# The expert bias b2 added by VectorE for six of eight experts, in place of PE products

**Profile.** How to read it: one execution, slowest core, us unless ns; L and a number is a source line. 1 busy time by engine, 2 the same in 40 slices (tenths; PEclk the granted TensorE clock), 3 DMA queues, 4 the chain that set the end, 5 groups by cost and what they waited for, 6 DMA issues and landing times.

```text
span 536.4 us, 8504 instructions
## 1 busy us (share of the span) xinstructions
PE 488.2 (91%) x3147; PEld 413.3 (77%) x3147; DVE 401.2 (75%) x710; ACT 291.3 (54%) x565; POOL 224.2 (42%) x182
## 2 busy tenths in 40 slices
PE   4879889999999999999888927999999999999990
PEld 3667668888888888888777825798998989899880
DVE  5788786889988988872477724736887878788984
ACT  2647675454554554554344322829476584948620
POOL 6748821789534443344026570000405041331544
PEclk9989989999999999999899778999999999999996
DMA  8700028000000000000535434340427071534111
GB/s 222 149 2 1 1 78 239 1 1 1 0 1 1 1 1 1 2 0 1 176 98 143 120 84 161 119 158 0 144 79 206 16 235 43 177 111 125 26 27 21
DMA packets 33920, 39.86 MB, mean 74 GB/s; under 512 B 9643, under 2 KB 29372, under 8 KB 33878
## 3 DMA queue, kind: packets, MB, share of 16 engines
q1 hardware_dynamic: 23558, 32.54, 20.6%
q0 software_dynamic: 9744, 6.24, 4.8%
q10 hardware_dynamic: 576, 0.52, 0.4%
HBM read 25.76 MB, written 15.00 MB: 76 GB/s over the span
## 4 chain that ended last, share of the span: by engine, by line
PE 75%; DVE 10%; issue 4%; ACT 4%; DMA 4%; POOL 2%; POOLq 0%; SPq 0%; DVEq 0%; ACTq 0%
PE PS L955 28%; PE PS L909 7%; PE PS L1138 5%; PE PS L1140 5%; PE PS L1139 5%; PE PS L1124 4%; PE PS L1126 4%; PE PS L1125 4%; PE PS L889 2%; DMA XY<-in_x 1%; PE PS L1107 1%; PE PS L885 1%; PE PS L992 1%; PE PS L886 1%; DVE hid_lo L1577 1%
## 5 line engine op out<-in xcount | busy, mean ns | idle before, releaser
L955 PE MATMUL PS<-YS,A 125*125 125x512 f32 x625 | 160.2, 404 | 1.4 <-ACT A L668 1.4
L668 ACT ACTIVATE A<-PS 125x500 fp32r<-125x500 f32 (+1 forms) x175 | 90.1, 596 | 81.1 <-PE PS L909 81.0
L955 PEld LDWEIGHTS PS<-YS,A 125*125 125x125 f32 x625 | 112.6, 188 | 26.5 <-ACT A L668 1.9
L602 POOL DMA_INDIRECT out<-yb,tok_i x32 | 51.3, 1602 | 159.0 <-issue 89.4
L1138 PE MATMUL PS<-w_hi,hid_hi 128*123 128x256 f32 x256 | 73.0, 285 | 0.0
L1140 PE MATMUL PS<-w_hi,hid_lo 128*123 128x256 f32 x256 | 71.9, 281 | 0.0
L1139 PE MATMUL PS<-w_lo,hid_hi 128*123 128x256 f32 x256 | 71.8, 280 | 0.0
L1577 DVE TENSOR_TENSOR hid_lo<-hid,hid_hi 128x492 fp32r<-128x492 f32 x64 | 42.8, 669 | 36.2 <-ACT hid_hi L797 36.0
L792 ACT ACTIVATE hid<-PS,b1c 128x492 f32<-128x492 f32 x64 | 42.9, 670 | 48.9 <-PE PS L1126 47.1
L557 POOL TENSOR_TENSOR acc<-acc,dev 125x512 f32<-125x512 f32 x23 | 37.1, 1615 | 69.3 <-ACT dev L707 69.1
L1313 DVE TENSOR_TENSOR OHV<-vT,lane_v 128x3150 bf16<-128x3150 bf16 x25 | 64.6, 2583 | 0.0
(11 more groups left out here) (213 smaller groups left out, 848.1 us busy)
## 6 DMA issues: line engine op xcount, KB each, us to landing
raw<-in_L_ffn_w SPq DMA_DIRECT2D x16, 1024.0 KB, 8.0
dispatched_rows<-empty SPq DMA_DIRECT2D x8, 469.0 KB
G<-dispatched_rows SPq DMA_DIRECT2D x8, 469.0 KB
XY<-in_x SPq DMA_DIRECT2D x5, 560.0 KB
out<-XY SPq DMA_DIRECT2D x5, 448.0 KB
out<-yb,tok_i POOLq DMA_INDIRECT x32, 6.4
dispatched_rows<-XY,slot_i POOLq DMA_INDIRECT x25, 4.0
dispatched_rows<-empty SPq DMA_DIRECT2D x8, 46.1 KB
```

What stands on the lines that cost most here:

```text
L602: pool.indirect_dma_start(out=out, out_offset=bass.IndirectOffsetOnAxis(ap=tok_i[:, e % 2, j:j + 1], axis=0), in_=yb[:, e % 2, j, :], in_o ...
L668: act.activation(A[(t + 1) % 2][:, :, c[0] * CN:(c[0] + n) * CN].rearrange("p q (c w) -> p c q w", w=CN), PS[0:NP, count_bank(t, s), 0:n * ...
L955: mm = pe.matmul(o, A[(t + 1) % 2][:, q, :], YS[:, q].rearrange("p c d -> p (c d)"), start=(i == 0), stop=(i == NT - 1))
```

**Old kernel.**

| | us |
|---|---|
| three executions | 538.57, 539.86, 536.46 |
| median | 538.57 |
| profiled execution, its time / its span | 538.17 / 536.4 |
| PE busy | 488.2 (91%) |
| weight load of PE busy | 413.3 (77%) |
| VectorE (DVE) busy | 401.2 (75%) |
| ScalarE (ACT) busy | 291.3 (54%) |
| GpSimd (POOL) busy | 224.2 (42%) |

**Reference program.**

```python
T, D = 3125, 256;  E = 8;  F = 1024
C = max(1, math.ceil(CAPACITY_FACTOR * T / E))
x = h.reshape(T, D)
logits = x @ gate_w + gate_b
probs = jax.nn.softmax(logits, axis=-1)
idx = jnp.argmax(probs, axis=-1)
prb = jnp.take_along_axis(probs, idx[:, None], axis=1)[:, 0]
...
hmid = jax.nn.relu(jnp.einsum('ecd,edf->ecf', buf, w1) + b1[:, None, :])
ybuf = jnp.einsum('ecf,efd->ecd', hmid, w2) + b2[:, None, :]
y_tok = ybuf[idx, pos_g] * (prb * kept)[:, None]
...
y = jnp.nan_to_num(y, nan=0.0, posinf=10000.0, neginf=-10000.0)
...
x = x + y
```

**Change tried.** For experts 0 to 5 the four bias products are left out; the first product of each PSUM bank opens it in their place. The six rows of b2 are broadcast once to all partitions by two transfers, behind the first weights, into memory that is free then. Before the replacement of not-a-numbers VectorE adds b2 times the probability to each of the four blocks, with one wait after the fourth. Experts 6 and 7 stay as they are.

```diff
+    BIAS_BY_DVE = NX - 2
...
+        b2_rows = p.place("b2_rows", [SP4, BIAS_BY_DVE, D])
...
             sp.wait_ge(sums_done, 1)
             weights(0, True)
+            for a, z in split(SP4, SSPLIT):
+                sp.dma_start(b2_rows[a:z], b2[0:BIAS_BY_DVE].unsqueeze(0).to_broadcast([z - a, BIAS_BY_DVE, D])
+                             ).then_inc(b2_rows_ld, 16)
...
+            def opens(e, j, f):
+
+                return e < BIAS_BY_DVE and j % 2 == 0 and f == 0
+
             def add_hidden(e, j, f):
...
-                pe.matmul(o, hid_hi[:, f, cols], h[:, f], start=False, stop=False, skip_group_check=True)
+                pe.matmul(o, hid_hi[:, f, cols], h[:, f], start=opens(e, j, f), stop=False, skip_group_check=True)
...
                 for j in range(4):
-                    bias_row(e, j)
+                    if e >= BIAS_BY_DVE:
+                        bias_row(e, j)
...
+            def add_b2(e, j):
+                ins = dve.scalar_tensor_tensor(out=yb[:, e % 2, j], in0=b2_rows[:, e], scalar=prb[:, e % 2, j:j + 1],
+                                               in1=yb[:, e % 2, j], op0=ALU.mult, op1=ALU.add)
+                if j == 3:
+                    then(ins)
+
             def finish(e, j0, j1):
                 dve.wait_ge(y_copied, 4 * e + j1)
+                if e < BIAS_BY_DVE:
+                    dve.wait_ge(b2_rows_ld, 32)
+                    for j in range(j0, j1):
+                        add_b2(e, j)
                 not_above(e, j0, j1)
```

More of the change, by code:

```diff
@@ L190, in gnn_then_moe @@
         acc = p.place("acc", [NP, 2, D])
+        p = Part("f", "f")
+        b2_rows = p.place("b2_rows", [SP4, BIAS_BY_DVE, D])
         p = Part("a", "oh")
@@ L347, in gnn_then_moe @@
         exped, probs_ready = sem("exped"), sem("probs_ready")
+        b2_rows_ld = sem("b2_rows_ld")
         ffn_done, y_copied, y_ready, finish_step = (
```

**Outcome.** Run time stayed within half a per cent, down by 0.38%.

The changed kernel took 535.35 us (median of 20 runs, 533.09 to 538.2) against 536.97 us before (median of 20). The ratio is 0.9962 with a 95% interval of 0.9948 to 0.9976, so 1.3 to 2.8 us were gained, of 3.1 us forecast. The medians lie 1.6 us apart.

The account below looks back on a forecast made before the run. PE was taken to bound the kernel from about 360 us to the last expert. From 538.6 us, 3.1 us were subtracted for removed products, with additions hidden and broadcast 0 to 0.5 us: 535.5 us, range 533.4 to 538.2.

Parts of the forecast that it names:

- the start of the sum: Time of the whole kernel before the change, from which the forecast subtracted its gain: 538.6 us.
- PE bounds the kernel in the experts: From about 360 us to the last expert PE sets the time, busy 25.00 of 25.00 us between 390 and 415.
- The worth of the products: Four bias products removed from PE give back 0.48 to 0.66 us an expert, 2.9 to 3.9 us for six.
- VectorE's additions would be free: Before the next expert's first hid_lo: about 1.5 us added, 0.90 us idle, 0.6 us delay left, kept from PE.
- The broadcast: One write of 0.76 MB of b2 to all partitions, some 6 us on a queue, counted as 0 to 0.5 us.
- The rows and the scatter move without harm: In the experts, the scatter and the loading of later rows move by 1.5 us; no cost was counted.
- The work after the last product untouched: At the kernel's end nothing changes, as experts 6 and 7 keep their products.
- The strongest way to a slower kernel: VectorE's 1.5 us reaches PE in six experts through late hid_lo or rows: 9 us cost, 545 us; slower by over 1%: 0.04.

**Why the prediction was right, and what in it was wrong.**

The forecast of 535.5 us, with no change beyond 1%, stood (535.35 us measured), but that it came so close is luck. The four bias products of an expert were worth more than forecast (5.1 us in place of 3.4), VectorE's additions, taken as free, gave back 3.6 us, and the start of the sum, 538.57 us as the median of three executions, lay 1.6 us above the median of twenty. The gain itself was 1.6 us in the medians, of 3.1 us forecast.

**The main cause of the measured outcome.** Removing four bias products from PE is worth 0.85 us in each of six experts, about 5 us. With them removed and VectorE's additions left out too, the trace is 5.08 us shorter from the second expert on, and the kernel took 529.54 us, 0.9874 of before. The additions put 1.67 us per expert in front of VectorE's first low part of the next hidden layer (`hid_lo`). PE turns the rows of the next expert once an expert, and from one such turning to the next its pace can be read. In five experts the additions make PE wait for ScalarE's relu, and give back about 0.7 us each, 3.5 us; with 0.2 us behind them it is 3.6 us in all. The distance from one turning to the next fell only from 23.67 and 23.82 to 23.56 and 23.62 us, where PE alone would have taken 22.84 and 22.94. What is left is 1.4 us in the trace from the second expert on, and 1.6 us (1.3 to 2.8) in the medians.

**PE bounds the kernel in the experts: right.** Before, PE ran without a gap from 366 to 487 us, and the chain of waits ran through it alone. In the Trainium skill, Perfetto Trace Analysis, section Identifying the Most-Contended Engine, matmul busy time is called a poor measure of how close a kernel is to its limit, and the share of the window in which weights are loaded a better one; from 390 to 415 us that share was 22.76 of 25 us, and the trace agrees: with PE's bias products gone and nothing added to VectorE, five experts became shorter by 4.2 us, from 118.64 to 114.42.

**The worth of the products: wrong, too small.** The prediction took 0.48 to 0.66 us an expert: four times the 0.12 us of a plain product, up to what the chain of waits shows for the four, of which it held a part to be passed on to the next product. The distance that holds the group shrank by 0.83 us: 1.59 us from the turning's start to the first product on w2 before, 0.76 us after. Nothing was passed on: the 0.65 us of the chain went in full, and the turning in front of the group got shorter as well, from 0.94 to 0.76 us to the next group's start. The weight load shows it: it stood idle 0.16 us before the first bias product, and not before the first product on w2 after the change. A group costs the distance between its neighbours without it, not what the chain writes beside it. A product with only 40 rows is no cheaper in loading its weights: 180 ns against 183 ns for 128 rows, both with 123 columns. The Trainium skill says so too (TensorE: Matmul & The Clock Gate, section LDWEIGHTS): the load's time goes by the columns of the stationary operand and not by its rows.

**VectorE's additions would be free: wrong in the changed kernel, right in the old one.** The prediction had their size (1.5 us, 1.67 measured), and set it against the 0.90 us that VectorE stood idle before the first hid_lo. It said that the rest, 0.6 us, would be made good within a few blocks and that the two buffers of the hidden block keep it from PE. With PE's products kept, that holds: with the same additions beside them the kernel took 537.77 us, 1.0005 of before. What it left out is that the removal itself uses up the slack. PE comes to the next hidden layer 0.88 us sooner after the turning, while VectorE's own way from the turning to that hid_lo runs through ScalarE and itself and doesn't shorten. So hid_lo comes 1.67 + 0.88 - 0.98 (the idle time there before) = 1.57 us after it could have started, and 1.53 was measured. Two gaps absorb a part of it. The third relu waits for the first hid_lo, as they share a buffer, and PE's fifth slice of the hidden layer waits for the third relu, as they share a PSUM bank. In the trace of before the first hid_lo ended 0.67 us ahead of the third relu, and that relu ended at 410.09 us, 0.46 us before PE's fifth slice started (410.55). Together they are 1.13 us. The remaining 0.40 us is the idle time that PE shows (0.38 to 0.43 us). By the starts of the products the hidden layer became 0.68 us longer: 0.55 us at the gap and the rest behind it.

So up to 1.13 us of lateness cost nothing, and what goes beyond it is paid. Three other kernels bear the sum out. With two additions in place of four (0.88 us) it gives 0.78 us, 0.75 was measured, and PE ran at 22.95 us an expert without a wait; the kernel took 0.9876 of before. With four additions and PE's products kept it gives 0.69 us, 0.68 was measured, and PE did not wait in the same five experts either; VectorE had as much work there as in the changed kernel (101.8 against 101.5 us in five experts), so its amount of work is not the cause. With eight additions (3.38 us) it gives 3.28 us, 3.24 was measured, and PE's wait was 2.1 us, which is 1.13 less.

**The broadcast: right.** It cost nothing that can be measured: the kernel with the broadcast, the additions and all of PE's products stood at 1.0005 (0.9981 to 1.0028) of before.

**The rows and the scatter move without harm: right, but closer than it looked.** VectorE's finishing of an expert's results comes first, and at its end the rows of a later expert are asked for; they are used 4.7 us later without a wait. With the 2.3 us for w2's low part taken from between the two, VectorE waited 1.4 to 2.4 us for them, and the kernel took 545.01 us.

**The work after the last product untouched: nearly.** The additions of expert 5 fall ahead of the last hidden layer. From the last turning to PE's first product of the last expert's results it became 24.50 us in place of 23.91. The chain of waits ends with VectorE's last finishing and the scatter, though, and from that turning to the end only 0.20 us were added.

**The strongest way to a slower kernel**, VectorE's 1.5 us reaching PE in each of six experts for 9 us, had the right mechanism at the wrong size: it came about in five experts with 0.7 us each, since 1.13 us are absorbed. The prediction gave a kernel slower by over 1% a chance of 4%, and its sum has nothing for this path.

**What to carry to other kernels.**

When work moves from the bounding engine to one with idle time, compute the slack after the move: the bounding engine's shorter path takes its saving out of the helper's slack before the added work does. Look for the wait that the new work stands in front of, count the buffers between it and the bounding engine in microseconds (here 1.13 us), and move only as much as fits: moving four products and adding back two of the four terms kept all of the gain. That run left part of the output out, so a complete kernel needs another place for the other half, and one tried re-ordering (545.01 us) made things worse by uncovering a transfer.

**What the runs showed of the hardware.**

TensorE's clock fell after a wait of about 2.1 us. With the additions done twice, PE stood idle for 2.07 to 2.14 us once in each of five experts; the records of the stretch between 415.4 and 418.6 us show a granted clock of 0.50, the lower level of 1.2 GHz, after 1.00 before the wait, and the products of 492 columns stood 0.41 us apart in place of 0.22. It came behind four of the five waits, 0.6 to 1.5 us after PE had gone on, each time at a cost of 1.6 us (26.84 to 26.87 against 25.26 us from turning to turning), and not behind the third, of 2.14 us. Waits of 0.4 us in the changed kernel, of 1.49 us in the last expert with the additions done twice, and of up to 1.6 us with w2's low part moved, left it at 1.00. The Trainium skill (TensorE: Matmul & The Clock Gate, Part 1: The HAM clock gate) has half rate as the level of an idle engine and full rate as that of a busy one; the trace agrees, with 0.50 behind four of five waits and 1.00 where PE was busy.

In this kernel groups of matmuls of different kinds cost more at their borders than inside. The four bias products, 0.12 us each by the pace of plain products of their width, were worth 0.83 us between a group of turnings and the products on w2: their starts at 393.04, 393.25, 393.37 and 393.49 us, and that of the product behind them at 393.69, stand 0.12 us apart inside, but 0.21 us behind the first and 0.20 us behind the last.
